# Attention with a mixture of experts: value latents and two gate and up tiles earlier in the opening, 16 idle transposes

### Which function is being tuned?

```python
x = L0_attn_x                      # (2, 1024, 256)
xn = layernorm(x)
# attention: 16 heads, 128 nope + 64 rope, query rank 192, key/value rank 64
q_latent = xn @ wq_down;  kv_latent = xn @ wkv_down
q = concat(q_latent @ wq_nope, rope(q_latent @ wq_rope))
k = concat(kv_latent @ wk_nope, rope(kv_latent @ wk_rope))
v = kv_latent @ wv_up
probs = softmax(causal(q @ k.T * scale))
attn = (probs @ v) @ wo
# experts: 32, top 8, inner width 96
w = softmax over the top 8 of (xn @ gate_w.T), 0 elsewhere
g, u = xn @ w_gate_proj, xn @ w_up_proj
ffn = (silu(g) * u * w) @ w_down_proj
return x + attn + ffn
```

### Which lines change?

No operation is altered or taken away. On TensorE the value latents (32 products) move ahead of the rope queries, the second gate and up tile moves ahead of the first maxima, the third ahead of the last three maxima, and 16 transposes of the identity, whose result nothing reads, are new. On ScalarE the second tanh comes ahead of the rounding of the queries. On VectorE each of the three gates moves up.

```diff
+            def keep_busy(count):
+
+                for _ in range(count):
+                    nc.tensor.transpose(ps_y[:, 0:P], ident[:, :], ident[:, :])
...
             keys(0)
             own_products()
             gate_up(0)
+            value_latent()
             queries_rope(0)
             queries_latent(0)
-            value_latent()
+            gate_up(1)
+            pe.wait_ge(kv_full, 2)
+            keep_busy(16)
             for u in range(2):
                 maxima(0, u)
             turn_routing()
             maxima(0, 2)
-            gate_up(1)
+            gate_up(2)
             for u in range(3, NMAX):
                 maxima(0, u)
-            gate_up(2)
             fold_a(1)
             turn_maxima(0)
...
             nc.scalar.activation(shifted[:, :, :], shifted[:, :, :], ACT.Exp).then_inc(route_exp, 1)
+            half_tanh(1)
             queries_rope_hi(0)
             keys_hi(0, 1)
             act.wait_ge(w_turned, 1)
             nc.scalar.activation(wrows[:, :], ps_s[1][0:E, 0:QN], ACT.Copy).then_inc(w_rows, 1)
-            half_tanh(1)
...
             keys_in(0, 1)
+            gate(0)
             route_choice()
             queries_in(0)
             queries_sum(0)
+            gate(1)
             queries_latent_full(0)
             route_weights()
-            gate(0)
             for u in range(3):
                 maximum(0, u)
-            gate(1)
+            gate(2)
             for u in range(3, NMAX):
                 maximum(0, u)
             join_maxima(0)
-            gate(2)
             fold_low(1)
```

### Where does the old version spend its time?

How to read it: one execution, slowest core, us unless ns; L and a number is a source line. 1 busy time by engine, 2 the same in 40 slices (tenths; PEclk the granted TensorE clock), 3 DMA queues, 4 the chain that set the end, 5 groups by cost and what they waited for, 6 DMA issues and landing times.

```text
span 240.5 us, 3465 instructions; the slowest of 8 cores (238.5 to 240.5 us)
## 1 busy us (share of the span) xinstructions
PE 218.7 (91%) x1150; PEld 176.4 (73%) x1150; DVE 173.0 (72%) x429; ACT 101.9 (42%) x239; POOL 69.9 (29%) x59
## 2 busy tenths in 40 slices
PE   0399679999999999999999999999999899989993
PEld 0256576788688958896789678976896589568972
DVE  1987996878986757993799378937896679665234
ACT  2167332637415371538153806282526252806310
POOL 4010060166103901291119201931084109400000
PEclk9999995999999999999999999999999999999999
DMA  5999900757202372235322582055208300000001
GB/s 157 268 323 319 250 34 24 186 129 256 68 3 64 90 188 90 68 85 160 121 68 34 123 211 72 12 165 188 65 3 234 82 3 1 0 0 3 1 0 44
DMA packets 12274, 25.20 MB, mean 105 GB/s; under 512 B 1472, under 2 KB 6880, under 8 KB 12256
## 3 DMA queue, kind: packets, MB, share of 16 engines
q1 hardware_dynamic: 12112, 24.91, 36.3%
q10 hardware_dynamic: 144, 0.07, 0.2%
HBM read 24.67 MB, written 0.29 MB: 104 GB/s over the span
## 4 chain that ended last, share of the span: by engine, by line
PE 74%; DVE 13%; ACT 5%; issue 4%; DMA 2%; SPq 0%; DVEq 0%
PE ps_gu L431 16%; PE ps_s L365 12%; PE ps_v L379 11%; PE ps_y L441 7%; PE ps_m L337 5%; PE ps_s L370 3%; PE ps_y L418 3%; PE ps_m L411 3%; DVE qf L755 2%; PE ps_m L291 2%; DMA routing<-in_xk 2%; PE ps_gu L273 2%; DVE ksin L717 2%; DVE kcos L718 2%; PE ps_m L346 1%
## 5 line engine op out<-in xcount | busy, mean ns | idle before, releaser
L431 PE MATMUL ps_gu<-xown,raw 128*128 128x256 f32 x192 | 47.4, 391 | 0.6 <-DVE hf L808 0.5
L365 PE MATMUL ps_s<-qf,kf 128*128 128x256 f32 (+7 forms) x256 | 42.8, 305 | 0.0
L431 PEld LDWEIGHTS ps_gu<-xown,raw 128*128 128x128 f32 x192 | 37.2, 196 | 6.8 <-issue 1.6
L940 POOL TENSOR_TENSOR kf<-kcos,ksin 64x512 f32<-64x512 f32 x30 | 39.6, 1320 | 3.3
L771 DVE CUSTOM_DVE_ANT_0 ps_m<-ps_m,dmask 128x512 f32<-128x512 f32 x48 | 32.5, 711 | 10.6 <-PE ps_m L337 10.0
L936 POOL TENSOR_TENSOR ksin<-ksin,sink 128x512 f32<-128x512 f32 x15 | 19.6, 1307 | 66.7 <-DVE ksin L717 66.1
L365 PEld LDWEIGHTS ps_s<-qf,kf 128*128 128x128 f32 x256 | 37.3, 191 | 1.3
L379 PE MATMUL ps_v<-prob,vst 128*128 128x128 f32 (+7 forms) x120 | 35.1, 407 | 0.0
L337 PE MATMUL ps_m<-khi,qhi 128*128 128x512 f32 x48 | 25.8, 573 | 4.3 <-ACT bfold L563 2.3
L594 ACT ACTIVATE prob<-ps_s 128x512 f32<-128x512 f32 (+2 forms) x40 | 21.7, 550 | 13.8 <-PE ps_s L370 13.6
L928 POOL TENSOR_TENSOR rope_lo<-raw_a,rope_hi 128x384 fp32r<-128x384 f32 x8 | 8.0, 999 | 66.5 <-ACT rope_hi L553 66.5
(11 more groups left out here) (130 smaller groups left out, 306.6 us busy)
## 6 DMA issues: line engine op xcount, KB each, us to landing
raw<-in_e SPq DMA_DIRECT2D x24, 384.0 KB, 4.7
raw_a<-in_a SPq DMA_DIRECT2D x8, 512.0 KB, 7.3
raw_b<-in_b SPq DMA_DIRECT2D x8, 480.0 KB, 6.6
routing<-wT_scratch SPq DMA_DIRECT2D x4, 192.0 KB, 4.3
routing<-wT_scratch SPq DMA_DIRECT2D x12, 64.0 KB, 4.3
routing<-wT_scratch SPq DMA_DIRECT2D x8, 96.0 KB, 4.1
routing<-in_xk SPq DMA_DIRECT2D x2, 256.0 KB, 4.2
routing<-in_xk SPq DMA_DIRECT2D x1, 512.0 KB, 7.5
```

Source lines behind the costliest of these rows:

```text
L365: nc.tensor.matmul(ps_s[U % 2][:, at:at + w], kf[b][:, e, keys_of], qf[b][:, e, own], start=at == 0, stop=False, skip_group_check=True)
L431: mm = nc.tensor.matmul(ps_gu[:, at:at + QN], raw[s][:, w], xown[:, k, :], start=k == 0, stop=k == 1, skip_group_check=True)
L940: nc.gpsimd.tensor_tensor(kf[n % 2][HALF[e], e, cols], kcos[HALF[e], cols], ksin[HALF[e], cols], ALU.add).then_inc(k_sum, 1)
```

### How fast was the old version?

| | |
|---|---|
| time, median of 3 (lowest to highest) | 242.42 us (242.33 to 243.3) |
| time of the profiled execution | 242.28 us |
| its span, core 1, the slowest | 240.5 us |
| spans of the 8 cores | 238.5 to 240.5 us |
| PE, DVE, ACT, POOL busy | 91%, 72%, 42%, 29% |
| PE on the chain that ended last | 74% |
| DVE on it | 13% |

### What did the forecast say?

The prediction took VectorE to carry the path in the opening (27 to 47 us). TensorE's 1.1 us lead is given back in the first pair; the sum is -0.1 us, with some tenths for lighter waits: 242.2 us, range 241.0 to 243.4.

### Faster or slower?

Slower: a run takes 0.92% more time than it did.

The kernel became slower: 245.39 us (median of 8 runs, 243.57 us the lowest) against 242.47 us in the same session, a ratio of 1.0092, interval 1.0062 to 1.0122. The profiled execution took 245.41 us, against 242.28; its cores span 240.3 to 243.6 us, against 238.5 to 240.5. The one time of 274.88 us is a run in which a whole die ran at a lower clock; the ratio leaves it out.

The account below looks back on a forecast made before the run.

Parts of the forecast that it names:

- The step that failed: Opening, at full clock: VectorE's 2.39 us wait goes, maxima end some 0.6 us sooner, scores about 1.1 us sooner.
- a wait of 0.9 us on VectorE: Ahead of the last maxima: VectorE does the third gate there and waits about 0.9 us for its tile.
- The rival that it named: TensorE idles about 2 us before the turned routing, clock halves, third tile takes 3.75 us: 243.6 us; slower 0.20.
- The head start: First scores in the opening: about 1.1 us sooner at full clock, with less ahead of them on TensorE.
- The query products: Behind the value latents on TensorE: about 1.7 us later, hidden by VectorE under first gate and choice of experts.
- The routing: Behind two gates of 0.84 us: turned 1.3 us later, weighing from about 48.3 us, TensorE's 1.1 us lead given back.

### Why was the prediction wrong?

The prediction gave 242.2 us, range 241.0 to 243.4, with no change as the likeliest; measured were 245.39 us, ratio 1.0092. Times "from the query latents to the first pair's fold" are those of one core, from its first product of the query latents to its first product of the value fold of the first pair; all edited instructions lie between the two.

**The main cause.** The third gate and up tile was moved from behind the last maxima to ahead of them. It had filled, with 1.97 us of products, the time until VectorE's fifth maximum frees the bank of PSUM (the memory that TensorE writes to) that TensorE's next products, the fold, need. Its gate on VectorE was moved too, ahead of the last three maxima, and on the slowest core it waits 2.47 us for the tile's tanh, so these maxima come later. TensorE now waits 2.00 us there on six of the eight cores (1.68 and 1.81 us on the others), and behind the wait the granted clock falls from 1.00 to 0.50 (2.4 to 1.2 GHz) on seven of them, for up to seven microseconds: on the slowest core the fold took 1.96 us where it takes 1.10, and the first scores 1.91 where they take 1.03. With that tile and its gate put back alone, everything else of the change left in, the kernel took 242.41 us, ratio 0.9994: the whole loss gone. No run puts back the tile or its gate by itself, so their shares in the wait are not shown. That it is mostly the clock, and less the wait, two readings show. Core 5 of the changed kernel had the same 2.00 us wait and kept clock 1.00: 37.99 us from the query latents to the fold of the first pair, against 41.75 on core 7, which fell twice, and 38.14 on the slowest core before. And with idle transposes in this and the earlier waits, in the changed order, every core of the profiled execution kept a mean of 0.996 or more and the kernel took 242.94 us, ratio 1.0029.

**The step that failed** is the one that took full clock for the likeliest case, with no term for a wait behind the last maxima. The prediction said that the second tile would run in time in which TensorE used to idle, and counted what the moves filled (1.97 us ahead of the query products, rightly) but not what they emptied: it put a wait of 0.9 us on VectorE for the third tile ahead of the last maxima (0.91 us on the core at full clock, 2.47 on the slowest), and nothing on TensorE, which then waits 2.00 us for these maxima. The list of what stands behind the last maxima was in the diff, and which bank the fold needs in the code of the kernel before: the wait could have been read off.

**The rival that it named** was of the right kind: TensorE idles, the clock halves, the kernel is slower, 243.6 us. It put the idleness ahead of the turned routing weights. That dip exists (0.57 to 0.61 from 38 to 42 us on four cores) and makes the third tile 3.09 us long on the slowest core; but the first waits are 1.05, 0.85 and 0.5 us, and the larger one is the 2.00 us behind. Two dips on one core, and a metric that takes the slowest of eight, make 245.4. The chance of 0.20 for slower was far too low for a change that reorders TensorE around waits of its own length, when before already showed dips of different length on different cores.

**The head start**, scores 1.1 us sooner at full clock, came out in its number but not as what it was taken for. With the waits filled the scores began 21.65 us after the query latents on every core, 1.15 us sooner than on the slowest core before. But that core was at clock 0.50 from 38 to 42 us. On three cores before, at clock 1.00 from 34 us on, they began 21.0 us after the query latents, 0.6 us sooner than in the changed order at full clock. The lead was the clock's and not the order's: the prediction set full clock after the change against a core at half clock before it.

**The query products** were to come 1.7 us later and hidden. They came 1.4 us later (6.95 us after the query latents on the slowest core, against 5.58), and nothing waited for them.

**The routing** was to be turned 1.3 us later and to take the head start back. It was 1.6 us later (15.22 us after the query latents, against 13.63 on the slowest core before), VectorE waited 2.35 us for the transfers on the core at full clock, and TensorE 1.07 us for a gate in the first pair. The weighing was to start at about 48.3 us; it did at 48.15 on that core and at 48.67 on the slowest. With the second gate put behind the routing weights and the third tile in its old place those waits at the tile went, and the mean time from the query latents to the first pair's fold fell from 37.99 us (third tile put back alone) to 37.45. So this step held, and it is one reason why even at full clock the change brings nothing: 38.0 us on core 5, against 36.4 to 36.7 on the three cores before that were at clock 1.00 from 34 us on. It isn't the loss of the slowest core: with the second gate moved alone, in the changed kernel, the time was 245.27 us, ratio 1.0115.

That the same program falls on one core and not on another fits what the Trainium skill states in "TensorE: Matmul & The Clock Gate", section "Part 1: The HAM clock gate": the window in which the clock's monitor watches the engine is free-running and "doesn't reset when your kernel starts". The traces agree as far as they go: cores 5 and 7 had the same wait of 2.00 us, at 41.8 and 42.9 us, and clocks of 1.00 and 0.50 behind it.

**What stays open.** With only the wait behind the maxima filled, the clock was 1.00 from 44 us on and the time from the query latents to the first pair's fold down to 38.66 us at most, but the kernel took 244.18 us, ratio 1.0071. About 0.5 us of that lies between those two instants; in the profiled execution the slowest core's opening was also late, before any edited instruction. In its timed runs the slowest core spanned 241.6 us (median), against 240.7 before and 243.6 in the changed kernel, and the time exceeded the longest span by 1.8 to 4.1 us where other kernels here have 1.7 to 1.8. No run here shows why. How the loss divides between the two dips of the clock, ahead of the last maxima and behind them, isn't settled by times, since no kernel filled the first alone, but the cores of the profiled executions show the second to be the larger. From the query latents to the first pair's fold, the changed kernel's core without a dip took 38.0 us, its three with the second alone 38.5 to 40.2, and its four with both 39.9 to 41.7. With the wait behind the maxima filled, the two cores with the first dip alone took 38.4 and 38.7 us, the six without a dip 37.2 to 38.3.

### What carries over to other kernels?

Before moving a block of TensorE work into an idle place, look at what waits in the place it leaves: a block whose length matches a wait is what hides it. In a multi-core kernel a new idle stretch of TensorE is to be priced with the clock behind it, at twice the duration for the products that follow, and for the unluckiest core, not for the mean one. A gain must be read off against a core that had the same clock: the slowest core before was slow by its clock, and an order that looks ahead of it can be behind the others. A gate moved ahead for one engine also delays what stands behind it on its own engine; here it was the routing weights, which feed transfers with a long way back.

### What did the runs show of the hardware?

- Behind the same wait of 2.00 us of TensorE the granted clock fell to 0.50 on some cores of one execution and stayed at 1.00 on core 5; in the changed kernel without its 16 transposes it stayed at 1.00 on cores 2 and 3. In the changed kernel, once down, it stayed so for 3 to 7 us, although TensorE was busy (2.50 of 2.50 us at clock 0.50 on core 7).
- Idle transposes, 1.91 us for 16, kept the clock up: with 50 of them in the waits no core's mean was under 0.996 in the profiled execution. That did not make the kernel faster than before, whose cores had 0.975 to 0.991.
- A mean clock of a core says little of its span: before, the core at 0.975 spanned 239.8 us and the core at 0.985 spanned 240.5. It matters which stretch falls.
